# One block of the second FFN product from seven quarter products back to eight, and half of the last block's final adds on GpSimd

**Profiler page.** How to read it: one execution, slowest core, us unless ns; L and a number is a source line. 1 busy time by engine, 2 the same in 40 slices (tenths; PEclk the granted TensorE clock), 3 DMA queues, 4 the chain that set the end, 5 groups by cost and what they waited for, 6 DMA issues and landing times.

```text
span 322.2 us, 4978 instructions
## 1 busy us (share of the span) xinstructions
PE 308.4 (96%) x1715; PEld 200.5 (62%) x1715; DVE 281.9 (87%) x622; ACT 209.6 (65%) x386; POOL 122.9 (38%) x101
## 2 busy tenths in 40 slices
PE   7999999999999999999999999999999999979793
PEld 6868888888686444444444444444478468768582
DVE  1698989997977699999999999899998689999986
ACT  2435785588377994566666663199869959878520
POOL 1076525634450699990370002341403200235342
PEclk9999999999999999999999999999999999999999
DMA  6999999999973397996990260342999978986137
GB/s 224 202 241 235 226 215 233 260 221 371 281 164 65 69 278 42 380 421 263 420 380 3 51 213 0 121 142 69 409 364 412 417 288 300 413 332 215 48 130 260
DMA packets 51912, 75.57 MB, mean 235 GB/s; under 512 B 20376, under 2 KB 35504, under 8 KB 47152
## 3 DMA queue, kind: packets, MB, share of 16 engines
q1 hardware_dynamic: 51696, 74.99, 77.7%
q10 hardware_dynamic: 192, 0.28, 0.3%
HBM read 45.89 MB, written 25.17 MB: 221 GB/s over the span
## 4 chain that ended last, share of the span: by engine, by line
PE 76%; DVE 13%; issue 4%; DMA 3%; SPq 2%; ACT 2%; DVEq 0%; ACTq 0%
PE bank L635 24%; PE bank L760 20%; PE bank L862 13%; PE bank L873 8%; PE bank L732 6%; DMA x_in<-in_x_dram 3%; DVE bank L1439 3%; DVE hidden L1262 2%; PE bank L747 2%; DVE hidden L1123 1%; DVE hidden L1417 1%; ACT w_t L1085 1%; DVE hidden L1423 1%; DVE bank L1449 1%; SPq L361 1%
## 5 line engine op out<-in xcount | busy, mean ns | idle before, releaser
L1262 DVE TENSOR_SCALAR_CACHE_REDUCE hidden<-bank,qb,hmax 128x512 f32<-128x512 f32 x62 | 47.4, 809 | 6.2 <-PE bank L760 3.8
L533 POOL TENSOR_TENSOR x_lo<-hidden,x_hi 128x512 fp32r<-128x512 f32 x28 | 35.4, 1296 | 45.7 <-ACT x_hi L953 45.7
L635 PE MATMUL bank<-x_hi,cw_hi 128*128 128x512 f32 x128 | 48.4, 394 | 0.8 <-DVE hidden L1128 0.6
L635 PE MATMUL bank<-x_lo,cw_hi 128*128 128x512 f32 x128 | 48.4, 390 | 0.0
L635 PE MATMUL bank<-x_hi,cw_lo 128*128 128x512 f32 x128 | 48.4, 389 | 0.0
L1282 DVE CUSTOM_DVE_ANT_0 hidden<-hidden,bank,hmax 128x512 f32<-128x512 f32 x66 | 45.9, 743 | 0.2
L616 POOL TENSOR_TENSOR pool_r<-pool_r,steps 128x512 f32<-128x512 f32 x16 | 20.6, 1299 | 66.3 <-DVE hidden L1425 37.4
L1085 ACT ACTIVATE w_t<-hidden,s_quant 128x512 uint8<-128x512 f32 x56 | 36.4, 721 | 9.8 <-PE bank L862 7.8
L1085 ACT ACTIVATE pool_q<-hidden,s_quant 128x512 uint8<-128x512 f32 x63 | 39.6, 712 | 0.4 <-PE bank L873 0.3
L760 PE MATMUL bank<-pool_r,pool_q 128*128 128x512 f16 x144 | 36.3, 379 | 0.0
L961 ACT ACTIVATE pool_r<-pool_q,winv 128x512 int8<-128x512 f32 x28 | 17.9, 711 | 21.6 <-DVE winv L1146 21.6
(11 more groups left out here) (170 smaller groups left out, 558.0 us busy)
## 6 DMA issues: line engine op xcount, KB each, us to landing
hidden_spill<-hidden SPq DMA_DIRECT2D x16, 1024.0 KB, 10.0
hidden<-hidden_spill SPq DMA_DIRECT2D x16, 1024.0 KB, 12.4
x_in<-in_x_dram SPq DMA_DIRECT2D x32, 256.0 KB, 7.1
pool_r<-in_x_dram SPq DMA_DIRECT2D x8, 1024.0 KB, 5.8
pool_q<-in_L_ffn_w_dram SPq DMA_DIRECT2D x7, 1024.0 KB, 10.2
out_dram<-pool_r SPq DMA_DIRECT2D x7, 1024.0 KB, 9.6
pool_r<-in_L_cond_W_dram SPq DMA_DIRECT2D x2, 1024.0 KB, 10.2
x_in<-in_L_ffn_w_dram SPq DMA_DIRECT2D x1, 1024.0 KB, 5.5
```

Of the source, the lines that this page charges most:

```text
L533: pool.tensor_tensor(x_lo[:, n % 2, k, :], x_t[:, k, :], x_hi[:, n % 2, k, :].bitcast(F32), ALU.subtract).then_inc(lo_ready, 1)
L635: return pe.matmul(REL[ot][:, :], w[:, k, ot * P:(ot + 1) * P], v[:, n % 2, k, :], start=(k == 0 and w is cw_hi and v is x_hi), stop=(k == ...
L1262: dve.tensor_scalar(hidden[:, at:at + TB], y_bank[:, :], qb1[:, ft:ft + 1], hmax[:, ft:ft + 1], ALU.add, ALU.max, accum_out=hmax[:, ft:ft ...
```

**Timings so far.**

| what | value |
|---|---|
| median of 3 runs | 324.08 us |
| profiled execution: its own time / its span | 324.02 us / 322.2 us |
| TensorE busy | 308.4 us (96%) |
| VectorE busy | 281.9 us (87%) |
| ScalarE busy | 209.6 us (65%) |
| GpSimd busy | 122.9 us (38%) |
| VectorE, plain position: bias, scale, add x (128x512), mean of each | 694, 697, 685 ns |
| VectorE, folded position: one pass over a result piece (128x256), mean | 421 ns |
| VectorE, one operand sum (L1417, L1420, L1423, L1425), shortest mean | 680 ns |
| GpSimd, one add of x (128x512), mean in the last 78 us | 1307 ns |

**Task.**

```python
relation = relu(einsum('bld,do->blo', concat([x, x_mean, hidden]), W) + b)
def quant_linear(x, w, b):
    xq, s_in = quant_act_uint8(x)                 # one scale for the tensor
    wq, s_w = quant_weight_int8_perchannel(w)
    bq = quant_bias_int32(b, s_in, s_w)
    return einsum('btd,fd->btf', xq, wq) + bq
h = relu(quant_linear(relation, w1, b1))
out = x + quant_linear(h, w2, b2)                 # "FFN2" is this second product
```

**Change tried.** Position 6 becomes plain: TensorE makes its four tiles, VectorE adds the bias, scales and adds x. In position 7, GpSimd adds x to all of row 0 and to the second half of rows 1, 2 and 3, once VectorE has scaled each; VectorE itself adds x only to the first half of rows 1, 2 and 3. The last stores are seven as before. `PLAIN`, `SUMS_OWNER`, `ROWS_OWNER` and `ACT_TILES` are worked out from `FOLDED` and follow it.

```diff
-        FOLDED = (2, 4, 5, 6, 7)
+        FOLDED = (2, 4, 5, 7)
...
         ROWS = {n: (0, 1, 2, 3) for n in BY_POOL}
-        ROWS[NB - 1] = (0,)
...
-        LAST_PIECES = [("m12b", 1, LAST), ("m22a", 2, LAST), ("m22b", 3, LAST), ("m11b", 1, FIRST),
-                       ("m21a", 2, FIRST), ("m21b", 3, FIRST)]
+        LAST_PIECES = [("m11b", 1, FIRST), ("m21a", 2, FIRST), ("m21b", 3, FIRST)]
+        LAST_TAKES = ("m12a", "m12b", "m22a", "m22b")
...
             for j in ROWS[NB - 1]:
                 sp.wait_ge(summed, rows_to(NB - 1, j))
-                store_last(j, slice(0, D))
-            for name, j, cols in LAST_PIECES:
-                sp.wait_ge(last_added, LAST_PIECES.index((name, j, cols)) + 1)
-                store_last(j, cols)
+                store_part(NB - 1, j, LAST if j > 0 else slice(0, D))
+            for i, (_, j, cols) in enumerate(LAST_PIECES):
+                sp.wait_ge(last_added, i + 1)
+                store_part(NB - 1, j, cols)
...
                 for r, j in enumerate(ROWS[n]):
                     xs = x_res[:, n % SLOTS * WC + j * D:n % SLOTS * WC + (j + 1) * D]
+                    if n == NB - 1:
+                        cols = LAST if j > 0 else slice(0, D)
+                        pool.wait_ge(fold_taken, takes_to(n, LAST_TAKES[r]))
+                        pool.tensor_tensor(xs[:, cols], xs[:, cols], OUT_ROWS[n % 2][:, j, cols], ALU.add
+                                           ).then_inc(summed, 1)
+                        continue
...
             def scale_row(n, row, cols, r):
-                if n == NB - 1 and row not in ROWS[n]:
+                if n == NB - 1 and row > 0 and cols == FIRST:
```

More of the change, by code:

```diff
@@ L499, in _, with store_part @@
             reuse(3)
+            def store_part(n, j, cols):
+                at = n % SLOTS * WC + j * D
+                sp.dma_start(out_blocks[(n + SLOTS) % NB, :, j, cols], x_res[:, at + cols.start:at + cols.stop]
+                             ).then_inc(stored[n % 2], 16)
             for n in range(SLOTS, NB - 1):
                 store(n)
[L502 to L505, removed]
             for j in ROWS[NB - 1]:
                 sp.wait_ge(summed, rows_to(NB - 1, j))
-                store_last(j, slice(0, D))
-            for name, j, cols in LAST_PIECES:
-                sp.wait_ge(last_added, LAST_PIECES.index((name, j, cols)) + 1)
-                store_last(j, cols)
+                store_part(NB - 1, j, LAST if j > 0 else slice(0, D))
+            for i, (_, j, cols) in enumerate(LAST_PIECES):
+                sp.wait_ge(last_added, i + 1)
+                store_part(NB - 1, j, cols)
             sp.wait_ge(stored[0], 16 * SLOTS)
-            sp.wait_ge(stored[1], 16 * (SLOTS - 1 + len(ROWS[NB - 1]) + len(LAST_PIECES)))
+            sp.wait_ge(stored[1], 16 * (SLOTS - 1 + TJ + len(LAST_PIECES)))
         @block.gpsimd
```

**After the run.** About level: a run takes 0.36% less time than it did.

The changed kernel takes 323.15 us (median of 20 runs, 321.58 to 324.43); the kernel before, beside it, takes 324.15 us (median of 20). The ratio is 0.9964, with a 95% interval of 0.9947 to 0.9980: faster by 0.36%, and clear of noise, though it is only a third of the 3 us or so that TensorE gains on the way. Ratios and intervals are not the quotient of two medians and leave out the odd slow execution, more than 1.5% above the fastest of its kernel: one of 329.53 us of the kernel before, and further down one of 329.49 us with position 6 plain and nothing else. The profiled execution took 323.03 us, its span is 321.2 us.

A forecast was written before the change was run, and what follows sets the result against it. TensorE and VectorE take turns setting the pace. TensorE's 2.9 us earlier start is given back (2.1 plus about 1 us), and 0.9 to 1.0 us off the tail gives 322.7 us, range 320.8 to 324.0.

The forecast's parts named there:

- The step on the positions: Without next-position sums on VectorE, position 5 takes 12.5 us, position 6 13.8; TensorE reaches position 7 near 301.8.
- The step on the stall: VectorE waits some 4 us for position 7's load (lands 297.1) in position 6; TensorE loses 2.1 us before sixth product.
- what follows the sixth product: In position 7, about 1 us more lost before the third product, TensorE ending near 317.1, as before.
- The step on the tail: Tail: three 0.42 us adds move to GpSimd; VectorE ends about 1.4 us after TensorE, near 318.5, saving 0.9 to 1.0 us.

**Why the prediction was right, and what it did not see.**

- The time: 322.7 us was forecast, with a range of 320.8 to 324.0 and "faster by over 0.3%" as the likeliest; 323.15 us was measured, ratio 0.9964 (0.9947 to 0.9980). The gain of 0.36% passes the line of 0.3% narrowly, and its interval reaches down to 0.20%.
- **The main cause.** Making position 6 plain gives TensorE about 3 us (position 5 from 14.46 to 12.24 us, position 6 from 14.75 to 13.82), and all of it is lost again because VectorE's add of x to position 6 waits for the load of position 7's x. VectorE stood 4.4 us for it, TensorE's position 7 grew from 12.4 to 16.5 us, and TensorE ended 0.75 us later than before. The 1.0 us that is left is made behind TensorE's end: VectorE ends 1.24 us after it, where it was 2.41, and the last transfer ends 2.16 us after VectorE, where it was 2.74 (0.75 - 1.17 - 0.58 = -1.00 us in the profiled spans, 322.2 to 321.2). With that one wait turned to position 6's own load the kernel took 319.51 us, ratio 0.9859 (0.9816 to 0.9902). Then TensorE does not wait in position 7, and it takes 12.4 us. VectorE's own work is not the obstacle.
- The step on the positions (5 at 12.5 us, 6 at 13.8, position 7 from 301.8) held: 12.24, 13.82 and 301.31. Its reason was incomplete: it put the slowness of 5 and 6 down to the sums that VectorE makes there for the next position, but position 4 makes such sums too (from 268.78 us) and took 13.3 us and not 14.5.
- The step on the stall held closely: landing forecast at 297.1, measured 296.93; VectorE ready for position 7 at 307.3, measured 307.14; TensorE held up 2.1 us before the sixth product, measured 2.26.
- Mis-sized: what follows the sixth product. I took about 1 us more and TensorE's end at 317.1 (the terms as written, 301.8 + 12.4 + 2.1 + 1.0, add up to 317.3); it was 317.80. From the sixth product on, where the matmuls alone fill 8.0 us (12.4 less the 4.4 of the first 40), it took 9.70 us. The prediction did not see that the granted clock would fall to 0.50 after a standstill of 2.3 us. From 308.1 to 313.3 us the clock gave away 1.1 x 0.25 + 1.8 x 0.50 + 2.3 x 0.23 = 1.7 us, part of it under waits that were there anyway. With spare matmuls in the standstill the clock stayed at 1.00 and the same stretch took 8.88 us in the trace, 0.9 us over its matmuls, which is the 1 us forecast; the median did not show the difference (323.52 us, ratio 0.9974, 0.9954 to 0.9994).
- The step on the tail had VectorE's part right and the transfers missing. VectorE was to end 1.4 us after TensorE and ends 1.24 after it, where it was 2.4; but as TensorE ended late, VectorE ended at 319.04 and not at 318.5, only 0.42 us sooner than before instead of 0.9 to 1.0. That the span still lost 1.0 us is due to the transfers behind VectorE, which took 0.58 us less and which the prediction did not count: two misses of about 0.5 us cancel, and that is luck. The adds on GpSimd are also worth nothing by themselves. With them alone the kernel took 324.28 us, ratio 1.0008 (0.9985 to 1.0031), for VectorE ended 1.15 us sooner while position 6's 1 MB store, issued at 314.6, kept the transfers going without a gap until near the end. The plain position alone gave nothing certain either: 324.52 us, ratio 0.9986 (0.9957 to 1.0015), with VectorE 2.40 us behind TensorE. The profiled executions suggest that the 1 us comes from the two together: with the plain position the 1 MB store is issued at 311.2 us and the time behind VectorE's end is 2.2 us, with or without the moved adds, and the moved adds let VectorE end sooner. The intervals of the times are too wide for that to be called shown.

**What to carry to other kernels.**

When work moves from one engine to another, read what the new engine's code waits for: a semaphore shared by all odd blocks was harmless for the old positions and held the new one for somebody else's load. A gain of TensorE upstream lasts only if the engine that feeds it can start on time; sum that engine's backlog up to the next point where TensorE needs it. And before shortening the last engine's tail, look at whether the transfers after it are already running without a gap.

**What the runs showed of the hardware that I had not expected.**

In the profiled execution a standstill of TensorE of 2.3 us, after a position run at full clock, was followed by a granted clock of 0.50; in the kernel with position 6 plain alone, one of 2.4 us was followed by 0.58 (mean from 309.37 to 312.3 us). With spare matmuls in the standstill the mean clock was 0.999 or 1.0 in all 12 runs. Of the changed kernel's 20 runs half show a mean clock of 0.995, as the profiled one does, the others 0.999 or 1.000. Their medians are 323.95 and 322.58 us. What part of that is the clock is open: a later load lengthens the standstill, and may bring both the fall and the longer time, and the runs with spare matmuls spread over 322.61 to 324.74 us at full clock. Two parts of the differences between executions stand in the traces: position 6 begins at 287.49, 288.01 or 288.42 us, a difference that is there already where position 5 begins, and from there to VectorE's first add of x it is 9.46 us in the changed kernel and 10.22 and 9.96 in the two variants with the same wait.

A 1 MB store took 15.4 us from issue to landing (275.22 to 290.58) while the transfers moved 5.4 MB in all, mostly at 350 to 450 GB/s, where the 1 MB store at 314.6 in the kernel before took 4.5. The Trainium skill, page "DMA: Bandwidth & Descriptors", section "Two DMAs through the same engine are not ordered", says that what orders transfers for a kernel is each one's completion semaphore; by that, the wait for position 7's load was no proof that position 6's x was there, besides being late. In the trace that x had landed at 287.4 us, 9.5 us before the wait let VectorE go.
